# Value projection of a fused transformer-like kernel: from one f32 product per token group to three split f32r products, in another place of TensorE's order

### What is the reference?

```python
def proj(W, b):
    return (x @ W.T + b).reshape(Bb, Ss, H, DH).transpose(0, 2, 1, 3)
Q, K, V = (proj(Wq, bq), proj(Wk, bk), proj(Wv, bv))
...
out = jnp.where(use_sparse[:, None, None, None], sparse_out, dense_out)
out = out.transpose(0, 2, 1, 3).reshape(Bb, Ss, Dd)
return out @ Wo.T + bo
...
# L2: low-rank stage, x is the stream after attention
low = jnp.einsum('bsd,brd->bsr', x, Ab)
return ALPHA * jnp.einsum('bsr,bor->bso', low, Bb)
```

### What does the change do?

The values are made of three f32r products for each group (x1 high by Wv high, x1 high by Wv low, x1 low by Wv high), 12 instead of 4 for each block. The pair of split weights grows by Wv: ScalarE's copy and GpSimd's subtraction in the preparation take 384 columns instead of 256. In each step `values(n)` stands ahead of `low(n - 1)` and `scorer_in(n + 1)` instead of after them.

```diff
-        wqk_p = parts("wqk", [P, 2 * D])
+        wqk_p = parts("wqk", [P, 3 * D])
...
-            pool.tensor_tensor(wqk_p[1][:, :], attn_s[:, A_Q:A_V], wqk_p[0][:, :], ALU.subtract).then_inc(wqkl_sb, 1)
+            pool.tensor_tensor(wqk_p[1][:, :], attn_s[:, A_Q:A_O], wqk_p[0][:, :], ALU.subtract).then_inc(wqkl_sb, 1)
...
-            act.activation(wqk_p[0][:, :], attn_s[:, A_Q:A_V], ACT.Copy).then_inc(wqk_sb, 1)
+            act.activation(wqk_p[0][:, :], attn_s[:, A_Q:A_O], ACT.Copy).then_inc(wqk_sb, 1)
...
             def values(i):

                 at(pe, x2_sb, i)
+                wv = [w[:, 2 * D:3 * D] for w in wqk_p]
                 for g in range(G):
-                    last = mm(pV[:, P * g:P * g + P], x1T[:, P * g:P * g + P], wv_s[:, :], start=True, stop=True)
+                    tok = slice(P * g, P * g + P)
+                    mm(pV[:, tok], x1p[0][:, tok], wv[0], start=True, stop=False)
+                    mm(pV[:, tok], x1p[0][:, tok], wv[1], start=False, stop=False)
+                    last = mm(pV[:, tok], x1p[1][:, tok], wv[0], start=False, stop=True)
                 last.then_inc(v_ps, 1)
...
             def step_of(n, last, next_block=True):

+                values(n)
                 if last is None:
                     pe.wait_ge(w_low, 3)
                 low(n - 1)
                 if next_block:
                     scorer_in(n + 1)
-                values(n)
                 scores(n, 0)
```

### What did one profiled run look like?

One profiled execution on the slowest core, in us unless ns is written; L12 is line 12 of the kernel. 1 busy time (PEld: TensorE's weight loads), 2 busy tenths in 40 slices (PEclk: granted clock), 3 DMA queues, 4 the chain that ended last, 5 costly groups with the idle time before them and its releaser, 6 DMA issues.

```text
span 279.9 us, 13447 instructions
## 1 busy us (share of the span) xinstructions
PE 243.9 (87%) x5226; PEld 179.7 (64%) x5226; DVE 201.4 (72%) x397; ACT 132.0 (47%) x221; POOL 105.3 (38%) x203
## 2 busy tenths in 40 slices
PE   0088999878899699999999999999999989999675
PEld 0053634446767587778777867786788758668554
DVE  2983898799589857996899689969996997350031
ACT  3041174355358253935493448445743674453031
POOL 7050782317322532263416331633253235310350
PEclk9999799999999999999999999999999999999979
DMA  5979843477578705774677367727784873386211
GB/s 148 348 169 230 177 118 112 144 215 220 184 228 238 237 24 142 221 215 138 184 217 214 97 195 219 218 80 219 216 214 124 245 226 112 80 243 208 78 40 40
DMA packets 35953, 48.80 MB, mean 174 GB/s; under 512 B 11201, under 2 KB 16065, under 8 KB 35794
## 3 DMA queue, kind: packets, MB, share of 16 engines
q1 hardware_dynamic: 35922, 48.38, 60.9%
HBM read 44.17 MB, written 4.19 MB: 173 GB/s over the span
## 4 chain that ended last, share of the span: by engine, by line
PE 72%; DVE 8%; SPq 6%; issue 6%; DMA 5%; ACT 1%; POOL 0%; DVEq 0%
PE pB L709 9%; PE pB L742 8%; PE pB L660 7%; PE pB L664 6%; PE pB L661 6%; PE pX L635 5%; DMA ffn_s<-ffn_w_dram 4%; PE pV L650 4%; PE pB L777 3%; PE pB L778 3%; PE pV L656 3%; PE pX L602 3%; PE pV L622 3%; SPq L272 3%; PE pX L660 2%
## 5 line engine op out<-in xcount | busy, mean ns | idle before, releaser
L368 POOL COPY rw<-e3t_s 128x128 f32 x128 | 38.8, 303 | 53.3 <-issue 42.1
L342 POOL TENSOR_TENSOR sc<-sc,rmax 128x512 f32<-128x512 f32 x32 | 33.6, 1049 | 55.8 <-DVE rmax L1056 55.6
L742 PE MATMUL pB<-rw,hT 128*32 128x128 f32 x960 | 32.6, 275 | 1.0 <-issue 0.5
L461 ACT ACTIVATE ex<-sc 128x512 f32<-128x512 f32 x32 | 20.1, 628 | 21.6 <-POOL sc L342 21.2
L742 PEld LDWEIGHTS pB<-rw,hT 128*32 128x32 f32 x960 | 24.9, 109 | 6.4 <-issue 6.4
L709 PE MATMUL pB<-rw,hT 128*32 128x128 f32 x896 | 27.6, 274 | 1.2 <-issue 1.2
L709 PEld LDWEIGHTS pB<-rw,hT 128*32 128x32 f32 x896 | 23.8, 110 | 2.6 <-issue 2.1
L465 ACT ACTIVATE hT<-pB 128x512 f32<-128x512 f32 x28 | 16.7, 595 | 18.6 <-PE pB L664 18.5
L1046 DVE TENSOR_SCALAR kb<-pX,bqk,cols_s 128x512 f32<-128x512 f32 x32 | 24.2, 801 | 0.7 <-PE pX L664 0.7
L1062 DVE STREAM_TRANSPOSE pt<-ex 128x512 f32<-128x512 f32 x32 | 22.3, 697 | 3.0 <-ACT ex L461 3.0
L660 PE MATMUL pB<-x_h,ffn_h 128*128 128x512 f32 x50 | 21.4, 429 | 3.4 <-DVE x_h L1107 2.4
(11 more groups left out here) (185 smaller groups left out, 510.0 us busy)
## 6 DMA issues: line engine op xcount, KB each, us to landing
rw<-w_d SPq DMA_DIRECT2D x128, 256.0 KB, 3.0
rw<-fc2t_dram SPq DMA_DIRECT2D x4, 768.0 KB, 13.8
xT<-xt_dram SPq DMA_DIRECT2D x8, 256.0 KB, 2.8
xN<-xn_dram SPq DMA_DIRECT2D x8, 256.0 KB, 2.6
w_d<-rw SPq DMA_DIRECT2D x4, 512.0 KB, 3.2
out_dram<-o_s SPq DMA_DIRECT2D x7, 256.0 KB, 2.8
e3t_s<-e3t_dram SPq DMA_DIRECT2D x1, 1024.0 KB, 12.0
ffn_s<-ffn_w_dram SPq DMA_DIRECT2D x1, 896.0 KB, 11.0
```

The costliest lines, as they stand in the source:

```text
L342: pool.tensor_tensor(sc[:, g % 2, :, :], sc[:, g % 2, :, :], rmax[:, g % 2, :].unsqueeze(2).to_broadcast([P, H, S]), ALU.subtract).then_in ...
L368: pool.tensor_copy(rw[:, r, :, SHARED:D], e3t_s[:, bass.ds(e, 1), :, :].rearrange("p o c n -> p (o c) n"))\
L742: last = mm(ps[S * q:S * q + S, P * g:P * g + P], hT[:, c, tok], rw[:, Q4 * g + q, c, :], start=(c == 0), stop=(c == FC - 1))
```

### How fast was the old version?

| | |
|---|---|
| time, median of 3 (lowest to highest) | 283.06 us (281.67 to 284.8) |
| the profiled execution: time, span | 281.67 us, 279.9 us |
| TensorE (PE) busy | 243.9 us, 87% of the span |
| VectorE (DVE) busy | 201.4 us, 72% |
| ScalarE (ACT) busy | 132.0 us, 47% |
| GpSimd (POOL) busy | 105.3 us, 38% |
| chain that ended last | PE 72%, DVE 8% |
| mean granted TensorE clock | 0.988 of full speed |

### Did it help?

The kernel now needs 2.2% more time.

The changed kernel takes 291.12 us (median of 12 runs, 286.2 to 296.87); the kernel before took 282.75 us in 12 runs beside it (280.44 to 285.44). Some executions of either kernel are longer at a lower granted clock, and the ratio compares those that are not: 1.0224, 95% interval 1.0159 to 1.029, about 6.3 us slower (the medians of all runs lie 8.4 us apart).

What follows compares the result with a forecast made beforehand. The prediction took TensorE, busy for 87% of the span, to bound the kernel. Its terms, 4.3 - 1 + 2 + 0.3 = 5.6 us, gave about 288.5 us, range 281.5 to 298, with 0.68 for slower by over 1%.

Steps and rivals of the forecast that it cites:

- the 4.3 us for the dearer products: On TensorE, the addition of 0.54 us a block, made eight times: 4.3 us in all.
- the 1 us taken off for a filled wait: In the low-rank product, the values fill its 0.12 us wait for its low part: near 1 us less over the steps.
- The price of the products: On TensorE, 12 f32r products at 0.136 us each take 1.63 us a block, 0.54 us more than before.
- The place: The low-rank product ends later, pushing VectorE's masking, splits and first scores by some 0.8 us.
- the returning waits: On TensorE, part of the later masking returns as waits for the scores: 0.3 us in each of 7 steps, 2 us.
- a few tenths in the preparation: Ahead of the steps, the preparation adds some tenths, 0.3 us in the sum.
- Narrow products as dear as wide ones: On TensorE, the 12 take 2.7 us, 1.6 more per block; 297 us in all; no chance of its own given.
- At 0.07 us each: On TensorE, the values take 0.84 us; with filled waits, near 281 us; no chance of its own given.

Runs made afterwards that it cites:

- 16 instructions fewer: The changed kernel with the values of blocks 0 and 1 as the single f32 product again, in the new place; ratio 1.0122 against the kernel before.
- second trace of the change: The changed kernel run again without an edit and profiled; ratio 1.0255 (1.0183 to 1.0327) against the kernel before, span 285.9 us.

### Why was the prediction right in direction and size, and where its steps missed?

The forecast was 288.5 us, slower. The change measured 291.12 us against 282.75 us, a ratio of 1.0224, or about 6.3 us more. The main cause is what the change does to every block: a steady step, one pass through the loop, takes 28.10 us instead of 27.40, because the third of the three products makes the values dearer and because VectorE's masking of the low-rank result now begins 0.70 us later, which holds back the attention scores that TensorE needs next. The total of the forecast, 5.6 us, was close partly by luck: the 4.3 us for the dearer products were too much, the 1 us taken off for a filled wait did not exist, and nothing stood for the last step.

- **The price of the products.** The forecast took 12 f32r products at 0.136 us each, 1.63 us a block, 0.54 us more than the f32 products. They ran every 0.11 us, 1.29 us a block. The f32 products they replace cost 1.09 us where they stood, but only 0.80 us in the new place, so the difference there is 0.49 us. The forecast set its price against 1.09 us, and against that the twelve cost only 0.20 us more; that its 0.54 us is near the 0.49 is luck, as both prices were too high by about 0.3 us. With f32 products in the new place the step was 27.61 us; with the split it is 28.10. With the split in the old place it was 27.79 against 27.40. The split is the larger part of the growth: 0.39 to 0.49 of 0.70 us. With two of the three products for each group the step was 27.63 us, as long as with f32 products, so it is the third product that costs.
- **The place.** The forecast had VectorE's masking 0.8 us later, since the low-rank product ends later. It is 0.70 us later, and VectorE waits 0.63 us for it where it did not wait before. TensorE then waits 0.77 instead of 0.39 us for the fourth scores, 0.38 us more; the forecast took 0.3 us for that. This mechanism was right. Moving the f32 products alone added 0.21 us a step, moving the split ones 0.31.
- **The filled wait.** The forecast took about 1 us off because the low-rank product waited 0.12 us for its low part, a wait that the values would fill. This step failed. In the trace before, the three products of the low-rank result followed each other after 0.23 us, their full pace; the 0.12 us lay behind the last of them, ahead of the scorer input. From its first product to the scorer input it took 0.81 us before and 0.85 us in the new place, so nothing was given back. TensorE reaches the third scores 0.32 us later than before: 0.20 for the values, 0.04 for the low-rank product, the rest in small gaps behind.
- **The sum over the run.** The forecast counted the added products in all eight blocks, the returning waits in seven, and a few tenths in the preparation. No term stood for the last step, and this term is what the sum lacked. That step grew by 2.5 us (23.76 to 26.23), and TensorE stopped in it twice, for 1.32 and 1.73 us, 254 instructions apart and with nothing in the profile that it waited for. With 32 idle instructions put at the head of the old kernel and nothing else changed, the same two stops stood at the same products, 1.32 and 2.55 us long. With 16 instructions fewer ahead of the changed last step they were gone and that step took 24.36 us. So the place of the stops is set by how many instructions stand ahead: the change lengthens TensorE's program by 32 up to there, and its blocks of instructions then end inside runs of short products. What the stops cost the whole kernel is less certain. The kernel before has such stops too, in its steps 1 and 2: 3.5 us in all, against 4.9 us in the changed kernel. The kernel with 16 instructions fewer was 1.2% slower than before (1.0057 to 1.0187) against 2.2% (1.0159 to 1.029), intervals that overlap. And with the 32 idle instructions two of four runs took as long as before, 282.46 and 282.61 us, and in the traced one of them TensorE waited 2 us less for weights later on.
- **The sum against the trace.** Between the trace of before and the second trace of the change, the growth is 5.1 us up to the seventh masking, which is mostly the 0.70 us a step, 2.5 us in the last step, and 1.6 us less behind the eighth masking, where before had 3.4 us at the lower clock: 6.0 us in all.
- **The rivals.** Narrow products as dear as wide ones would have given 2.7 us a block and 297 us; at 0.11 against 0.23 us in one trace that is excluded. At 0.07 us each, 0.84 us a block, the time would have ended near 281 us; the pace of 0.11 excludes that too, and the way itself does not lead there: with two products for each group the values took 0.85 us a block, and the step was still 0.23 us longer than before and the kernel 1.1% slower, because the masking waits for the later low-rank product.
- **The preparation.** The wider split of the weights took ScalarE 0.52 instead of 0.42 us and GpSimd 0.99 instead of 0.72. Both were done by 15.3 us, and TensorE first used the pair at 27.95 us. The first addition of block 0 came at 26.65 us instead of 26.93, so the tenths put down for the preparation did not appear.

Not settled: the mean granted clock of the changed kernel was 0.965 to 0.976 in four executions and that of before 0.976 to 0.994 in seven beside them. The trace of before has no stretch at the lower level between 33 and 268 us; both traces of the change have one between about 60 and 69 us, in the first steps of the pipeline, where TensorE waits for inputs and weights. The split products are not needed for it: the f32 products in the new place had 10.2 us at the lower level from 61 us on, and the kernel before with 32 idle instructions 3.4 us from 65.5 us. In the second trace of the change the two steps around it are 0.9 and 0.8 us longer than before; if 0.7 of each is the block work, the clock cost a few tenths there, an estimate. With the split products in the old place it stayed low for 17 us and the kernel took 294.75 us (287.3 to 295.57). No run here isolates what made it fall.

### What carries over to other kernels?

Before moving work ahead of a small product, look at who waits for that product: here the masking, two splits and the first scores on VectorE hung on it, and eight microseconds into the step TensorE waited for what followed from them. Price a replaced product by what it costs in the new place, since the same four f32 products took 1.09 us in one and 0.80 in the other. Changes that lengthen a program can move a stop for instructions into a run of short products: look for "issue" in the middle of a group of equal instructions, and shift the code by a few idle instructions to see whether it moves. Then look at the whole time too: a delay in one step can be given back where the engine would have waited anyway.

### What did the runs show of the hardware?

- f32r products of 128 columns, each with its own weights of 128 columns, follow every 0.11 us; of 512 columns every 0.23 us. A quarter of the columns costs half the time. The Trainium skill, TensorE: Matmul & The Clock Gate, section Back-to-back issue gap, gives about 81 ns for a product of 128 columns with its load in a steady stream; this f32r stream measured 112 ns, and the measurement decides.
- Four f32 products of 128 columns took 0.80 us between f32r products and 1.09 us between two groups of small f32 tiles. The cause of the difference was not isolated.
- TensorE stopped for 0.2 to 2.7 us with nothing in the profile that it waited for, always on the first pass through a piece of code (the steps 1, 2 and 7) and never in the later passes through the loop. The pairs of stops lay 127 products, 254 instructions, apart in every kernel that shows a pair; with 32 instructions put ahead they came 16 products earlier. The stops above 1 us stood in runs of short products; the one in front of a wide product took 0.27 us. The profile counts 21 packets and 0.34 MB on queue q8, of the kind "instruction": 16 KB a packet.
